# Row scores in two places of two banks, with maxima over 896 and 1024 columns

### What does this kernel compute?

```python
qh, kh, vh = (split(q), split(k), split(v))          # (b, 12, 1056, 8)
scores = jnp.einsum('bhqd,bhkd->bhqk', qh, kh) / jnp.sqrt(jnp.float32(HD))
causal = jnp.tril(jnp.ones((s, s), dtype=scores.dtype))
scores = scores * causal + -10000.0 * (1.0 - causal)
weights = jax.nn.softmax(scores, axis=-1)
ctx = jnp.einsum('bhqk,bhkd->bhqd', weights, vh)
```

### What was edited?

The ring of four places with one bank each becomes one of two places with two banks each. The diagonal's two banks, the seven blocks of each pair of query tiles, and the text scores (1024 keys) each take one place, and are read by a single maximum over 1024, 896 and 1024 columns. TensorE claims a place at its first bank and signals it after its second. The second group of `times_v` moves from behind step 8 to behind step 9. The minimum over a head's blocks now follows the whole diagonal of the next head, where it followed its first bank.

```diff
-AV_AFTER = {5: (8, 7, 6, 5, 4), 8: (3, 2)}
+AV_AFTER = {5: (8, 7, 6, 5, 4), 9: (3, 2)}
-BANKS = ((DIAG, 0), (DIAG, 1), *((kind, big) for big in PAIRS for kind in (FOUR, REST)), None)
+PLACES = (DIAG, *PAIRS)
...
-    banks = [(u, x) for x in BANKS if x]
+    places = [(u, x) for x in PLACES]
     if u % TEAM == 0:
-        banks[TEXT_AFTER + 1:TEXT_AFTER + 1] = [(u, (TEXT, 0)), (u, (TEXT, 1)), (u, (TEXT_TEXT, 0))]
-    return banks
+        places[1:1] = [(u, TEXT), (u, TEXT_TEXT)]
+    return places
...
-S1_RING = 4
+S1_RING = 2
...
-        s1P = [psum[:, i, :] for i in range(S1_RING)]
+        s1P = [psum[:, 2 * i:2 * i + 2, :] for i in range(S1_RING)]
...
-                x, place = u % RING2, s1P[n % S1_RING]
+                x, place = u % RING2, s1P[n % S1_RING].rearrange("p a c -> p (a c)")
...
                 if kind == TEXT:
-                    nc.vector.tensor_reduce(team[:, which:which + 1], place, AX_X, ALU.max, negate=True).then_inc(s1_read, 1)
+                    nc.vector.tensor_reduce(team[:, 0:1], place, AX_X, ALU.max, negate=True).then_inc(s1_read, 1)
...
                 elif kind == DIAG:
-                    ends = blocks[:, x].rearrange("p (i e) -> p i e", e=2 * NT)[:, 2 * which:2 * which + 2, ::2 * NT - 1]
+                    ends = blocks[:, x].rearrange("p (i e) -> p i e", e=2 * NT)[:, :, ::2 * NT - 1]
...
-                    if which == 0 and u:
+                    if u:
                         best_of_blocks(u - 1)
                 else:
-                    at, many = (at_pair(which), GRP) if kind == FOUR else (at_pair(which) + GRP, NT - 1 - GRP)
-                    nc.vector.tensor_reduce(blocks[:, x, at:at + many], by_block[:, 0:many], AX_X, ALU.max, negate=True
+                    at = at_pair(kind)
+                    nc.vector.tensor_reduce(blocks[:, x, at:at + NT - 1], by_block[:, 0:NT - 1], AX_X, ALU.max, negate=True
                                             ).then_inc(s1_read, 1)
...
+                place = claim(u, TEXT)
                 for bank in range(2):
-                    place = claim(u, (TEXT, bank))
                     for pair in range(2):
...
-                    last.then_inc(s1_done, 1)
-                place = claim(u, (TEXT_TEXT, 0))[:, 0:NTXT]
+                last.then_inc(s1_done, 1)
+                place = claim(u, TEXT_TEXT)[:, 0, 0:NTXT]
...
-                place = claim(u, (DIAG, bank))
+                place = (claim(u, DIAG) if bank == 0 else place_in_ring(u, DIAG))[:, bank]
...
-            def pair_scores(u, kind, big):
+            def pair_scores(u, big, bank):
...
-                place = claim(u, (kind, big))
+                place = (claim(u, big) if bank == 0 else place_in_ring(u, big))[:, bank]
...
-                    if t == products[-1][0]:
+                    if bank and t == products[-1][0]:
                         last.then_inc(s1_done, 1)
```

More of the change, by code:

```diff
@@ L97 @@
 LAST_KEYS = [max(NTH_KEYS[p[0]] for p in CHUNKS[n]) for n in range(NS2)]
-TEXT, TEXT_TEXT, DIAG, FOUR, REST = "text", "text by text", "diagonal", "four blocks", "the other blocks"
+TEXT, TEXT_TEXT, DIAG, PAIR = "text", "text by text", "diagonal", "seven blocks of a pair"
 PAIRS = (7, 6, 5, 4)
@@ L303, in early_fusion_kernel @@
         blocks = sb("blocks", [P, RING2, NBLK])
-        textmax = sb("textmax", [P, RING2, 3])
+        textmax = sb("textmax", [P, RING2, 2])
         nmax = sb("nmax", [P, RING2, NTT])
@@ L1061, in best_of_blocks @@
                 x = u % RING2
-                dve.wait_ge(s1_read, NTH[u, BANKS[-2]] + 1)
+                dve.wait_ge(s1_read, NTH[u, PLACES[-1]] + 1)
                 if u >= RING2:
@@ L1068, in best_of_blocks @@
                                         ).then_inc(nm_ready, 1)
-            for n, (u, (kind, which)) in enumerate(USES):
-                x, place = u % RING2, s1P[n % S1_RING]
+            for n, (u, kind) in enumerate(USES):
+                x, place = u % RING2, s1P[n % S1_RING].rearrange("p a c -> p (a c)")
                 team = textmax[:, u // TEAM % RING2]
@@ L1076, in _ @@
                 if kind == TEXT:
-                    nc.vector.tensor_reduce(team[:, which:which + 1], place, AX_X, ALU.max, negate=True).then_inc(s1_read, 1)
+                    nc.vector.tensor_reduce(team[:, 0:1], place, AX_X, ALU.max, negate=True).then_inc(s1_read, 1)
                 elif kind == TEXT_TEXT:
-                    nc.vector.tensor_reduce(team[:, 2:3], place[:, 0:NTXT], AX_X, ALU.max, negate=True).then_inc(s1_read, 1)
+                    nc.vector.tensor_reduce(team[:, 1:2], place[:, 0:NTXT], AX_X, ALU.max, negate=True).then_inc(s1_read, 1)
                 elif kind == DIAG:
-                    ends = blocks[:, x].rearrange("p (i e) -> p i e", e=2 * NT)[:, 2 * which:2 * which + 2, ::2 * NT - 1]
+                    ends = blocks[:, x].rearrange("p (i e) -> p i e", e=2 * NT)[:, :, ::2 * NT - 1]
                     nc.vector.tensor_reduce(ends, by_block.rearrange("p (i e) k -> p i e k", e=2), AX_X, ALU.max, negate=True
                                             ).then_inc(s1_read, 1)
-                    if which == 0 and u:
+                    if u:
                         best_of_blocks(u - 1)
                 else:
-                    at, many = (at_pair(which), GRP) if kind == FOUR else (at_pair(which) + GRP, NT - 1 - GRP)
-                    nc.vector.tensor_reduce(blocks[:, x, at:at + many], by_block[:, 0:many], AX_X, ALU.max, negate=True
+                    at = at_pair(kind)
+                    nc.vector.tensor_reduce(blocks[:, x, at:at + NT - 1], by_block[:, 0:NT - 1], AX_X, ALU.max, negate=True
                                             ).then_inc(s1_read, 1)
@@ L1378, in claim, with place_in_ring @@
                     pe.wait_ge(s1_read, n - S1_RING + 1)
-                return s1P[n % S1_RING]
+                return place_in_ring(u, use)
+            def place_in_ring(u, use):
+                return s1P[NTH[u, use] % S1_RING]
             def operands(u):
@@ L1388, in text_scores @@
                 pe.wait_ge(qtext_step, 2 * (u // H) + 2)
+                place = claim(u, TEXT)
                 for bank in range(2):
-                    place = claim(u, (TEXT, bank))
                     for pair in range(2):
-                        last = mm(place[2 * NTXT * pair:2 * NTXT * pair + 2 * NTXT], qtext[:, k, m + pair],
+                        last = mm(place[2 * NTXT * pair:2 * NTXT * pair + 2 * NTXT, bank], qtext[:, k, m + pair],
                                   ks[:, k, m + pair, bank * BANK:bank * BANK + BANK], start=True, stop=True, skip_group_check=True)
-                    last.then_inc(s1_done, 1)
-                place = claim(u, (TEXT_TEXT, 0))[:, 0:NTXT]
+                last.then_inc(s1_done, 1)
+                place = claim(u, TEXT_TEXT)[:, 0, 0:NTXT]
                 for pair in range(2):
@@ L1412, in diagonal_scores @@
                 yield BANK
[L1413 to L1416, removed]
+                last = mm(place.rearrange("p (n k) -> p n k", k=P)[:, :, HALF:P],
+                          halves[half:half + HALF, 0:2].rearrange("p a c -> p (a c)"),
+                          above[half:half + HALF].rearrange("p (n k) -> p n k", k=P)[:, :, 0:HALF],
+                          start=False, stop=True, skip_group_check=True)
+                if bank:
+                    last.then_inc(s1_done, 1)
                 yield BANK // 2
-            def pair_scores(u, kind, big):
+            def pair_scores(u, big, bank):
                 half, q, kk = operands(u)
-                place = claim(u, (kind, big))
+                place = (claim(u, big) if bank == 0 else place_in_ring(u, big))[:, bank]
                 small = NT - 1 - big
-                if kind == FOUR:
+                if bank == 0:
                     products = ((big, 0, BANK, 0),)
@@ L1436, in row_scores @@
             def row_scores(u, n):
[L1438 to L1445, removed]
+                use, bank = divmod(n, 2)
+                if u % H == 0 and n == 0:
+                    pe.wait_ge(qkv_loaded[u // H % RING2], LOADED[u // H])
+                if PLACES[use] == DIAG:
+                    yield from diagonal_scores(u, bank)
+                else:
+                    yield from pair_scores(u, PLACES[use], bank)
             def maxima_as_rows(u):
```

### Where does the old version spend its time?

How to read it: one execution, slowest core, us unless ns; L and a number is a source line. 1 busy time by engine, 2 the same in 40 slices (tenths; PEclk the granted TensorE clock), 3 DMA queues, 4 the chain that set the end, 5 groups by cost and what they waited for, 6 DMA issues and landing times.

```text
span 1282.8 us, 39330 instructions
## 1 busy us (share of the span) xinstructions
PE 1141.0 (89%) x15183; PEld 759.5 (59%) x15183; DVE 981.7 (77%) x2176; ACT 788.9 (61%) x1595; POOL 386.3 (30%) x1056
## 2 busy tenths in 40 slices
PE   6869999989999999999999999999988777767775
PEld 6658888845555555555555555555545555555554
DVE  2435555469989998899888999898947887887874
ACT  0211221215887888878888888888746766765774
POOL 5000010011121211211212122111105777775673
PEclk8979999968999999999999999999987988887978
DMA  9357777721403224132141321413201021210100
GB/s 277 68 150 215 214 222 207 209 78 36 88 23 73 61 44 87 30 69 65 41 82 34 72 66 35 83 39 101 60 10 38 26 77 44 69 59 14 49 29 28
DMA packets 84719, 104.94 MB, mean 82 GB/s; under 512 B 18200, under 2 KB 72633, under 8 KB 82587
## 3 DMA queue, kind: packets, MB, share of 16 engines
q1 hardware_dynamic: 84450, 102.39, 31.3%
q0 software_dynamic: 96, 0.20, 0.0%
HBM read 64.03 MB, written 37.81 MB: 79 GB/s over the span
## 4 chain that ended last, share of the span: by engine, by line
PE 64%; DVE 13%; POOL 11%; issue 4%; ACT 4%; DMA 2%; SPq 1%; POOLq 0%; DVEq 0%; ACTq 0%
PE psum L1498 20%; PE psum L1469 12%; PE psum L1304 9%; DVE blocks L1088 4%; PE psum L1336 4%; PE psum L1475 3%; PE psum L1430 3%; DVE textmax L1077 2%; PE psum L1407 2%; POOL dq L811 2%; POOL sd L779 2%; PE psum L1342 2%; PE psum L1413 2%; POOL root L780 1%; PE psum L1410 1%
## 5 line engine op out<-in xcount | busy, mean ns | idle before, releaser
L942 ACT ACTIVATE shared<-psum 128x512 f32<-128x512 f32 x960 | 505.5, 583 | 137.4 <-PE psum L1475 112.3
L1088 DVE TENSOR_REDUCE blocks<-psum 128x4 f32<-128x512 f32 (+1 forms) x768 | 422.9, 615 | 51.6 <-PE psum L1430 51.6
L1469 PE MATMUL psum<-qs,ks 51*128 51x512 bf16 (+7 forms) x1728 | 327.9, 280 | 9.6
L1498 PE MATMUL psum<-shared,vs 128*9 128x160 f32 (+8 forms) x6144 | 283.7, 295 | 0.0
L1430 PE MATMUL psum<-ks,qs 51*128 51x512 bf16 (+1 forms) x960 | 223.2, 324 | 6.4 <-DVE textmax L1077 6.1
L1475 PE MATMUL psum<-below,halves 64*128 64x64 bf16 (+3 forms) x1920 | 206.8, 195 | 0.0
L1469 PEld LDWEIGHTS psum<-qs,ks 51*128 51x128 bf16 x1728 | 128.5, 94 | 129.7 <-ACT shared L942 78.5
L1498 PEld LDWEIGHTS psum<-shared,vs 128*9 128x9 f32 x6144 | 131.1, 90 | 73.3 <-issue 49.8
L1475 PEld LDWEIGHTS psum<-below,halves 64*128 64x128 bf16 x1920 | 149.4, 95 | 26.0 <-issue 0.6
L1304 PE MATMUL psum<-shared 128*128 128x192 f32 x768 | 137.1, 337 | 22.7 <-DMA shared<-in_xT 19.3
L742 POOL COPY nmsort<-nmax 128x4 f32<-128x4 f32 x96 | 17.9, 186 | 448.3 <-DVE nmax L1067 447.8
(11 more groups left out here) (158 smaller groups left out, 1834.3 us busy)
## 6 DMA issues: line engine op xcount, KB each, us to landing
shared<-in_xT SPq DMA_DIRECT2D x15, 1536.0 KB, 8.6
context<-av SPq DMA_DIRECT2D x96, 118.1 KB, 1.9
qs<-q_parts SPq DMA_DIRECT2D x96, 99.0 KB
ks<-k_parts SPq DMA_DIRECT2D x96, 99.0 KB
embedded<-shared SPq DMA_DIRECT2D x16, 384.0 KB, 9.1
shared<-embedded SPq DMA_DIRECT2D x8, 768.0 KB, 5.1
q_parts<-shared SPq DMA_DIRECT2D x16, 288.0 KB, 2.7
k_parts<-shared SPq DMA_DIRECT2D x16, 288.0 KB, 3.6
```

What stands on the lines that cost most here:

```text
L942: nc.scalar.activation(w32[:, n * BANK:n * BANK + CHUNK_W[n]], s2P[(seq * NS2 + n) % RING3][:, 0:CHUNK_W[n]], ACT.Exp).then_inc(exp_done, 1)
L1088: nc.vector.tensor_reduce(blocks[:, x, at:at + many], by_block[:, 0:many], AX_X, ALU.max, negate=True).then_inc(s1_read, 1)
L1469: last = mm(place[:, at:at + w], kk[:, keys], q[:, P * j + a:P * j + a + w], start=True, stop=True, skip_group_check=True)
L1498: last = mm(place, value, mine, start=j == (NT if c == 0 else NT - 1), stop=True, skip_group_check=True)
```

### How long did it take before?

| | us |
|---|---|
| median of 3 runs | 1285.13 |
| lowest, highest | 1284.32, 1292.07 |
| the profiled execution | 1284.64, span 1282.8 |
| PE busy (TensorE products) | 1141.0 |
| VectorE busy (DVE) | 981.7 |
| ScalarE busy (ACT) | 788.9 |
| GpSimd busy (POOL) | 386.3 |

### What was expected?

TensorE was taken to bound the attention stage (busy 97.41 of 100 us). Plain heads added nothing and 24 text heads lost 0.75 us each, 18 us in all, giving 1303 us, range 1286 to 1317.

### Faster or slower?

Slower: a run takes 6.8% more time than it did.

The changed kernel takes 1375.59 us (median of 4 runs, 1370.63 to 1380.41), against 1285.59 before in the same comparison: ratio 1.068, 95% interval 1.064 to 1.073. It is slower by 90 us. The forecast was 1303.

What follows compares the result with a forecast made beforehand.

Steps and rivals of the forecast that it cites:

- changes their order only: Attention stage, TensorE: moving two keys' products with the values behind the last step was taken to cost nothing.
- Plain heads otherwise: Heads without text scores: nothing gained, as VectorE doesn't set the end, and nothing lost, as each product finds its place free.
- The text head: Each of 24 heads with text scores: the next pair waits for the text's place, 0.75 us lost per head.
- the third product's delay, 0.70: After the text scores: third product starts near 632.12 in place of 631.42, 0.70 us lost.
- 0.05 for what follows: Text head: exponentials behind the third product start later too, so 0.75 us was taken in place of 0.70.
- the 18 forecast for the whole change: Attention stage: 24 text heads at 0.75 us lost each, 18 us in all.

### Why was the prediction wrong?

**The main cause of the outcome.** The change takes 1375.59 us against 1285.59. TensorE does a head in ten steps, 0 to 9, with groups of products with the values between them. Of the 90 us, some 43 come from a line that has nothing to do with the maxima: the products with the values of key tiles 3 and 2 moved from behind step 8 to behind step 9. With that line put back alone the changed kernel took 1330.76 us in place of 1375.59, and the old kernel with that line moved alone took 1328.75 in place of 1286. Plain heads grew from 6.52 to 7.01 us. Half of this is a wait. Step 9 writes into the bank that the exponential of step 6 reads. Behind step 8 the 0.80 us of products filled the time until that exponential ended; moved behind step 9, they come after the wait. With this exponential cut from 512 to 128 columns, which leaves out part of the computation and ends it early, plain heads of the changed kernel took 6.77 us, and those of the old kernel stayed at 6.52. The other half, 0.25 us, stayed: step 9 alone takes 0.42 us and steps 0 and 1 take 1.21, where the three in one run took 1.39. Why they take longer apart was not tested by itself; no product waited there any more, but the weight loads of step 9 still showed a wait of 0.27 us for the exponential, where it had been 0.50.

**The step that failed.** The prediction said that moving two keys' products behind the last step "changes their order only". It looked at whether the row scores would find their places free, and not at what the moved work had been covering in the other ring, the one between TensorE and ScalarE: with ten steps over three banks, step 9 reuses the bank of step 6. Nor did it ask what a short step costs once it stands by itself. So it put at nothing a term that measured 0.49 us in each head, 43 us in all.

**Plain heads otherwise: right.** The prediction held that two places of two banks are enough in a plain head and that VectorE's saving brings nothing there. With the line put back, a plain head takes 6.52 us with the new places and the fused maxima, exactly as with four single banks. With the line put back and the text scores spread over two places, VectorE's busy share of the attention stage was 87% where it had been 90% before, and no head became shorter.

**The text head: right in kind, 0.96 us in place of 0.75.** The prediction had the next pair wait until the text's 1024 columns were written and read, 1.95 us after the text products begin. The trace has 620.79 - 618.91 = 1.88. It took the third product's delay, 0.70, and 0.05 for what follows. Measured from the same start, that product came only 0.55 us late (2.27 us in place of 1.72), but the wait held back the scores for ScalarE too: the next exponential ran at 621.24 to 621.84, TensorE waited for it at once, and the values' products began 3.46 us after the text in place of 2.48. The undersized term is this second wait. The sum of the text part is 22 x 0.96 = 21 us, near the 18 forecast for the whole change.

**The clock: missing from the prediction.** In 11 of 22 text heads the granted clock fell from 1.00 to 0.50, that is from 2.4 to 1.2 GHz. Nine of these falls were short, one of them about 3 us, and cost 1.3 us each. Two were longer, one of them 6.7 us, and cost 2.8 us each; all make 17 us. In the kernel before, the clock was 1.00 from 310 us to the end of the stage. TensorE had stood still for 0.9 us a short while earlier in each text head. With the text scores halved over two places and nothing else changed, the clock stayed at 1.00 (1338.89 us). But the standstill alone does not decide it. With the text place whole and only the exponential of step 6 cut short, TensorE stood still for the same 0.9 us in every text head, and the clock fell in 3 of 22 (1342.5 us, one execution). With the moved line put back, which takes the wait for the exponential away, it still fell in 8 of 22. The Trainium skill, "TensorE: Matmul & The Clock Gate" (Part 1), describes two levels, half rate after idleness and full rate after sustained work; the rows here show these two levels, though in a stage in which TensorE is over 90% busy and none of its waits is longer than 0.9 us. Why one text head fell and the next, with the same wait, didn't, was not settled.

**The start of the stage: missing too.** For the first three heads there is only the hand-over between TensorE and VectorE. The prediction read the ring's depth only where TensorE has other work between. The text read that follows came 7.9 us later than before (this contains the other losses of the first heads). It came 3.7 us later with only the line put back, and 5.1 us later with the line put back and the text scores halved. What causes this delay was not tested by itself.

**The sum.** The moved line 43, the text heads 21, the clock 17 and the start of the stage 8 make 89 of 90 us. The forecast had the text heads, at 18 us, and none of the others. With the line put back and the text halved the kernel takes 1295.67 us, still 0.7% over the kernel before (interval 0.4 to 0.9%), and no combination of its parts that was run came out faster than 1286.

### What carries over to other kernels?

Before a block of work is moved in an in-order queue, ask which wait it covers where it stands, in every ring that the queue serves and not only in the one that is being changed, and what short step it leaves standing alone. Fusing an engine's reads lengthens the time for which a buffer is held. Here VectorE wasn't what the stage waited for, so its saving was worth nothing, and the longer hold was paid in the text heads, where no other work covered it. The Trainium skill, "Perfetto Trace Analysis" (Optimizing Scalar/DVE Operations), says that larger operations help if the engine is saturated, and that breaking them up may help where the engine only causes gaps on others; the fused text read and its halving, 1375.59 to 1338.89 us, agree.

### What did the runs show of the hardware?

Fusing two reads of PSUM saved less than their durations suggest. A maximum over 512 columns takes 684 ns, 132 of them beyond 1.08 ns a column. Yet four single reads follow each other so closely that a pair takes 1.055 us (eight in 4.33, four in 2.22), and a fused pair takes 1.01 (two in 2.10, one in 1.09). The saving is about 0.05 us for each read left out, as the rest already overlapped.

A stall of TensorE of 0.9 us, repeated every 30 us in a stage in which it is otherwise over 90% busy, was followed by stretches at half clock in 11 of 22 cases. The same stall was followed by them in 8 of 22 with the moved line put back, and in 3 of 22, all at the start, with the exponential of step 6 cut short. In the old kernel with the one line moved, where no wait of TensorE's was over 0.5 us from 400 us on, the clock stayed at 1.00. So past the start of the stage a long stall went before every fall, and it did not always bring one.

In this kernel a short step cost more by itself than in company: step 9 took 0.42 us standing alone and 0.18 (1.39 - 1.21) as part of a run.
